# Mixture of experts: routing weights reach the partitions by transfers through DRAM, and the second products trail the first by 7 to 14 units

## The diff under test

The spread products, `sel`, the three-part split and `weight_ps` are gone. The weights are transposed in fp32, copied by ScalarE to `rows`, stored to DRAM, and each expert's row is loaded back into all 128 partitions (two rows into 64 each where two experts share a unit) of one of 4 or 6 buffers `wide`. The turn of a block now comes within that same block, 7, 3, 5 or 3 units in (L0 to L3), and the logits of the next block two units later. The second product of unit u follows the first products of unit u + LAG, with LAG 14, 7, 9 and 7. The products of gate and up are held in LAG + 2 buffers, and `out_ps` has two buffers. The first products of a stage no longer wait for the first block's weights.

```diff
-    LINKS = {"L0": 13, "L1": 12, "L2": 25, "L3": 11}[kind]
-    LOGITS_AT = 0
-    PER_UNIT = -(-STEPS // (NT - 3))
-    TURN_AT = NT - 1
+    LINKS = {"L0": 9, "L1": 8, "L2": 21, "L3": 7}[kind]
+    TURN_AT = {"L0": 7, "L1": 3, "L2": 5, "L3": 3}[kind]
+    LOGITS_AT = TURN_AT + 2
+    PER_UNIT = -(-STEPS // (NT - 4))
+    LAG = TURN_AT + (7 if kind == "L0" else 4)
+    HELD = LAG + 2
+    WIDE = 4 if F >= 128 else 6
+    PARTS_OF_WIDE = max(1, 128 // F)
...
-        weight_ps = ps("weight_ps", [128, 2, TB])
-        out_ps = ps("out_ps", [128, TB])
+        out_ps = ps("out_ps", [128, 2, TB])
         route_ps = ps("route_ps", [128, TB])
-        gated = sb("gated", [128, 2, TB])
-        hid1 = sb("hid1", [128, 2, TB]) if glu else None
+        gated = sb("gated", [128, 2 if glu else HELD, TB])
+        hid1 = sb("hid1", [128, HELD, TB]) if glu else None
         hid = sb("hid", [128, 2, TB])
-        wT = sb("wT", [96, 2, TB], BF16)
-        wT32 = sb("wT32", [96, 2, TB]) if has_down_bias else None
-        lg, rt, rw, rest = (sb(n, [128, SUB, E]) for n in ("lg", "rt", "rw", "rest"))
+        rows = sb("rows", [E, 2, TB])
+        wide_rows = sb("wide", [128, WIDE, TB])
+        in_dram = nc.dram_tensor(f"{name}_in_dram", (2, E, TB), F32, kind="Internal").ap()
...
+        def last_unit(k):
+
+            b, e = divmod(k, per_block)
+            return b * NT + NT - n_routed + e * per_expert + per_expert - 1
+
+        def weighed(u):
+
+            b, n = divmod(u, NT)
+            return b * n_routed + max(0, n + 1 - (NT - n_routed))
...
+        def turned_at(u):
+
+            b, n = divmod(u, NT)
+            return b if n == TURN_AT else None
+
+        def logits_at(u):
+
+            b, n = divmod(u - LOGITS_AT, NT)
+            return b + 1 if n == 0 and 0 <= b < NTB - 1 else None
+
+        def routing_at(u):
+            return logits_at(u - 1) if u else None
+
+        @block.sync
+        def _(sp):
+            for k in range(NTB * per_block):
+                b, e = divmod(k, per_block)
+                if e == 0:
+                    sp.wait_ge(s.taken, b + 1)
+                    sp.dma_start(in_dram[b % 2], rows[:, b % 2, :]).then_inc(s.stored, 16)
+                    sp.wait_ge(s.stored, 16 * (b + 1))
+                if k >= WIDE:
+                    sp.wait_ge(s.hid, weighed(last_unit(k - WIDE)))
+                size = 128 // PARTS_OF_WIDE
+                for n in range(PARTS_OF_WIDE):
+                    sp.dma_start(wide_rows[n * size:(n + 1) * size, k % WIDE, :],
+                                 in_dram[b % 2, PARTS_OF_WIDE * e + n].partition_broadcast(size)).then_inc(
+                                     wide_done[k % WIDE], 16)
...
-                    mm = nc.tensor.matmul(route_ps[0:96, q * 128:(q + 1) * 128],
-                                          parts[:, q].rearrange("p n e -> p (n e)"), ident_bf[:], start=True, stop=True)
-                mm.then_inc(s.wt_ps, 1)
+                    mm = nc.tensor.transpose(route_ps[0:E, q * 128:(q + 1) * 128], rw[:, q, :], ident[:])
+                mm.then_inc(s.turned, 1)
...
-            def spread(u):
-                b, n, tile = place(u)
-                if not is_spread(u):
-                    return
-                k = spreads(u) - 1
-                pe.wait_ge(s.wt, b + 1)
-                if k >= 2:
-                    earlier = u - 1 - per_expert
-                    pe.wait_ge(s.hid, earlier + 1 if per_expert > 1 else u - 1)
-                nc.tensor.matmul(weight_ps[:, k % 2, :], sel[:, tile // per_expert, :], wT[:, b % 2, :], start=True,
-                                 stop=True).then_inc(s.wps, 1)
 
             def down(u):
                 b, n, tile = place(u)
-                rows = shared if tile < 0 else 128
                 if n == 0:
-                    if b:
-                        pe.wait_ge(s.out_read, b)
+                    if b >= 2:
+                        pe.wait_ge(s.out_read, b - 1)
                     if has_down_bias:
-                        pe.wait_ge(s.wt, b + 1)
-                        nc.tensor.matmul(out_ps[:], bd[:], wT32[:, b % 2, :], start=True, stop=False)
-                pe.wait_ge(s.hid, u + 1)
-                mm = nc.tensor.matmul(out_ps[:], sd[:] if tile < 0 else wd[:, tile, :], hid[0:rows, u % 2, :],
+                        pe.wait_ge(s.taken, b + 1)
+                        nc.tensor.matmul(out_ps[:, b % 2, :], bd[:], rows[:, b % 2, :], start=True, stop=False)
+                if tile < 0:
+                    pe.wait_ge(s.hid1, u + 1)
+                else:
+                    pe.wait_ge(s.hid, weighed(u))
...
-                b, n, _ = place(u)
                 project(u)
-                if n == LOGITS_AT and b + 1 < NTB and u:
-                    logits(b + 1)
-                if u == 1:
-                    turn(0)
-                    spread(0)
-                    if LOGITS_AT == 0:
-                        logits(1)
-                if u >= 2:
-                    down(u - 2)
-                if n == TURN_AT and b + 1 < NTB:
-                    turn(b + 1)
-                if u:
-                    spread(u)
-            down(UNITS - 2)
-            down(UNITS - 1)
+                if turned_at(u) is not None:
+                    turn(turned_at(u))
+                if logits_at(u) is not None:
+                    logits(logits_at(u))
+                if u >= LAG:
+                    down(u - LAG)
+            for u in range(UNITS - LAG, UNITS):
+                down(u)
...
+                act.wait_ge(s.turned, b + 1)
                 if b >= 2:
-                    act.wait_ge(s.out, (b - 1) * NT)
-                if has_down_bias:
-                    nc.scalar.activation(wT32[:, b % 2, :], route_ps[0:96, :], ACT.Copy)
-                nc.scalar.activation(wT[:, b % 2, :], route_ps[0:96, :], ACT.Copy).then_inc(s.wt, 1)
+                    act.wait_ge(s.stored, 16 * (b - 1))
+                    act.wait_ge(s.out, (b - 2) * NT + 1)
+                nc.scalar.activation(rows[:, b % 2, :], route_ps[0:E, :], ACT.Copy).then_inc(s.taken, 1)
...
+                    V.tensor_scalar(rw[:], rw[:], 2.5, None, ALU.mult).then_inc(s.weights, 1)
                 assert links[0] == (b + 1) * LINKS, (kind, links[0])
...
+            def gate_up(u):
                 b, n, tile = place(u)
-                rows = shared if tile < 0 else 128
+                part = shared if tile < 0 else 128
                 dve.wait_ge(s.gated, u + 1)
+                dve.wait_ge(s.up, u + 1)
+                if u >= HELD and place(u - HELD)[2] < 0:
+                    dve.wait_ge(s.out, u - HELD + 1)
...
+            def weigh(u):
+                b, n, tile = place(u)
+                if tile < 0:
+                    return
+                dve.wait_ge(s.hid1 if glu else s.gated, u + 1)
                 if u >= 2:
                     dve.wait_ge(s.out, u - 1)
-                value = gated
-                if glu:
-                    dve.wait_ge(s.up, u + 1)
-                    bias = 0.0
-                    if tile < 0 and shared_bias:
-                        bias = bsb[0:rows, :]
-                    elif tile >= 0 and has_bias:
-                        bias = bb[:, tile:tile + 1]
-                    to = hid if tile < 0 else hid1
-                    V.scalar_tensor_tensor(out=to[0:rows, u % 2, :], in0=up_ps[0:rows, u % 2, :], scalar=bias,
-                                           in1=gated[0:rows, u % 2, :], op0=ALU.add, op1=ALU.mult).then_inc(s.hid1, 1)
-                    dve.wait_ge(s.hid1, u + 1)
-                    if tile < 0:
-                        dve.sem_inc(s.hid, 1)
-                        return
-                    value = hid1
-                k = spreads(u)
-                dve.wait_ge(s.wps, k)
-                V.tensor_tensor(hid[:, u % 2, :], value[:, u % 2, :], weight_ps[:, (k - 1) % 2, :],
+                k = spread(u)
+                dve.wait_ge(wide_done[k % WIDE], 16 * PARTS_OF_WIDE * (k // WIDE + 1))
+                value = hid1 if glu else gated
+                V.tensor_tensor(hid[:, u % 2, :], value[:, u % HELD, :], wide_rows[:, k % WIDE, :],
                                 ALU.mult).then_inc(s.hid, 1)
...
+            for u in range(UNITS + LAG - 1):
+                if u < UNITS and routing_at(u) is not None:
+                    steps = routing(routing_at(u))
+                if glu and u < UNITS:
+                    gate_up(u)
+                if u >= LAG - 1:
+                    weigh(u - LAG + 1)
+                if u >= LAG + 2 and (u - LAG - 2) % NT == NT - 1:
+                    add_output((u - LAG - 2) // NT)
+                for _ in range(PER_UNIT if turned_at(u + 2) is None else STEPS):
+                    next(steps, None)
...
```

More of the change, by code:

```diff
@@ L252, in moe_setup @@
     n_routed = E * F // 128
-    n_sel = min(E, n_routed)
     has_bias, has_down_bias = w.get("bias_a") is not None, w.get("down_bias") is not None
@@ L265, in moe_setup @@
```

(135 more changed lines are left out.)

6 lines of the change are left out of this document (2 added, 4 removed).

## What the kernel has to compute

```python
logits = x @ Wr (+ br)                    # tokens x E
w = top-k of softmax or sigmoid(logits)   # tokens x E, zero outside the top k
for e in range(E):
    L0:       h = relu(x @ W1[e] + b1[e])
    L1 to L3: h = silu(x @ Wg[e] + bg[e]) * (x @ Wu[e] + bu[e])
    out += w[:, e] * (h @ Wd[e] + bd[e])
L1 to L3: out += shared expert(x), not weighted
```

## Baseline

| | before |
|---|---|
| median of 3 runs | 9347.06 us (9336.45 to 9350.65) |
| the profiled execution | 9333.3 us, span 9331.6 us |
| mean granted TensorE clock | 0.917 |
| PE busy | 7811.5 us, 84% |
| DVE busy | 5853.5 us, 63% |
| ACT busy | 4528.7 us, 49% |
| DMA | 148.28 MB, 16 GB/s |
| busy PE, stretch 1716:2205 (first L0 MoE) | 477.07 of 489 us, DVE 202.74 |
| busy PE, stretch 8914:9324 (last L3 MoE) | 403.60 of 410 us, DVE 223.11 |
| one turn (four bfloat16 products) | 0.39 us of PE |
| one fp32 multiply by the weights on DVE | 0.69 us |

### One profiled run, no edit

How to read it: one execution, slowest core, us unless ns; L and a number is a source line. 1 busy time by engine, 2 the same in 40 slices (tenths; PEclk the granted TensorE clock), 3 DMA queues, 4 the chain that set the end, 5 groups by cost and what they waited for, 6 DMA issues and landing times. The chain is left out here.

```text
span 9331.6 us, 113480 instructions
## 1 busy us (share of the span) xinstructions
PE 7811.5 (84%) x40468; PEld 3444.7 (37%) x40468; DVE 5853.5 (63%) x9610; ACT 4528.7 (49%) x5720; POOL 433.0 (5%) x629
## 2 busy tenths in 40 slices
PE   6666888898688889769886867888888799997999
PEld 4442222444322234346542433322234333442344
DVE  6756888343588844439854544589966666553455
ACT  7874777433377743443334323357762455433232
POOL 0000000000000000001100000000000111100000
PEclk8777999999799999879998988989999799998999
DMA  0001000000100000002100000110000100000000
GB/s 11 1 1 46 15 18 8 19 0 2 43 18 15 11 19 1 1 29 68 51 9 2 9 2 10 26 28 18 16 9 3 49 21 15 15 0 1 0 15 9
DMA packets 168946, 148.28 MB, mean 16 GB/s; under 512 B 97392, under 2 KB 132528, under 8 KB 167152
## 3 DMA queue, kind: packets, MB, share of 16 engines
q1 hardware_dynamic: 168432, 141.48, 5.3%
HBM read 112.30 MB, written 27.53 MB: 15 GB/s over the span
## 5 line engine op out<-in xcount | busy, mean ns | idle before, releaser
L1235 DVE TENSOR_REDUCE a_halves<-a_ring 128x1 f32<-128x512 f32 (+3 forms) x3840 | 2311.8, 656 | 393.4 <-PE a_ring L1074 278.6
L1219 ACT ACTIVATE a_prob<-a_s_ps 128x1024 f32<-128x1024 f32 (+3 forms) x1920 | 1810.5, 980 | 825.6 <-PE a_s_ps L1111 820.4
L510 ACT ACTIVATE m_gated<-m_gate_ps,m_ba 128x512 f32<-128x512 f32 x896 | 615.2, 687 | 1329.5 <-PE m_gate_ps L427 1243.0
L1074 PE MATMUL a_ring<-a_ks,a_qs 51*128 51x512 bf16 (+3 forms) x3840 | 1070.1, 385 | 186.2 <-DVE a_halves L1235 160.4
L457 PE MATMUL m_out_ps<-m_hid,m_wd 128*128 128x512 f32 x2048 | 1051.4, 595 | 3.5 <-DVE m_hid L659 3.5
L1127 PE MATMUL a_o_ps<-a_prob,v 128*9 128x512 f32 (+3 forms) x7680 | 979.5, 592 | 2.9 <-ACT a_prob L1219 1.4
L1111 PE MATMUL a_s_ps<-a_qs,a_ks 51*128 51x512 bf16 (+3 forms) x3840 | 741.9, 379 | 117.9 <-ACT a_qs L1197 56.4
L659 DVE TENSOR_TENSOR m_hid<-m_gated,m_weight_ps 128x512 f32<-128x512 f32 x512 | 351.9, 688 | 559.2 <-PE m_out_ps L457 360.5
L650 DVE SCALAR_TENSOR_TENSOR m_hid<-m_up_ps,m_bb,m_gated 128x512 f32<-128x512 f32 x384 | 288.2, 751 | 466.7 <-PE m_out_ps L457 461.2
L457 PEld LDWEIGHTS m_out_ps<-m_hid,m_wd 128*128 128x128 f32 x2048 | 385.9, 191 | 479.0 <-issue 449.4
L1111 PEld LDWEIGHTS a_s_ps<-a_qs,a_ks 51*128 51x128 bf16 x3840 | 184.9, 93 | 996.1 <-ACT a_prob L1219 621.6
(11 more groups left out here) (483 smaller groups left out, 10414.2 us busy)
## 6 DMA issues: line engine op xcount, KB each, us to landing
s_cn<-c_rows SPq DMA_DIRECT2D x64, 512.0 KB, 3.6
heads<-i_part SPq DMA_DIRECT2D x192, 128.0 KB, 1.7
a_qs<-heads SPq DMA_DIRECT2D x768, 32.0 KB
a_ks<-heads SPq DMA_DIRECT2D x768, 32.0 KB
m_wa<-in_L_ffn_W SPq DMA_DIRECT2D x2, 2048.0 KB
m_wd<-in_L_ffn_W SPq DMA_DIRECT2D x2, 2048.0 KB
x<-in_L_attn_a_x SPq DMA_DIRECT2D x1, 2048.0 KB, 7.4
a_qs<-a_zero_bf SPq DMA_DIRECT2D x128, 12.0 KB
```

The source lines that it names most:

```text
L510: nc.scalar.activation(gated[0:rows, u % 2, :], gate_ps[0:rows, u % 2, :], ACT.Silu if glu else ACT.Relu, bias=bias).then_inc(s.gated, 1)
L1074: mm = nc.tensor.matmul(ring[:, (use + i) % 3, 0:keys], qs[rows, g, pair, q * 128:(q + 1) * 128], ks[rows, g, pair, kh * TB:kh * TB + keys ...
L1219: nc.scalar.activation(prob[:, step % 4, 2 * pair:2 * pair + 2, off:TB], s_ps[:, use % 2, :, off:TB], ACT.Exp, scale=SCALE).then_inc(s.s_r ...
L1235: V.reduce_max(halves[:, q // 4, j * 4 + q % 4, kh:kh + 1], ring[:, use % 3, 0:keys], AX.X).then_inc(s.ring_read, 1)
```

## On the chip

The edit saved 1.8% of the run time.

The kernel after the change takes 9174.88 us (median of 4 runs, 9173.22 to 9176.45) against 9347.06 us: ratio 0.9818, 95% interval 0.9806 to 0.9829, so 172 us less. The forecast was 9165 us.

What follows compares the result with a forecast made beforehand. TensorE was taken to set the pace in the eight MoE stages, busy 97 to 98%. Terms -135 - 64 - 15 - 20 + 42 + 10 = -182 us gave about 9165 us, range 9090 to 9245.

Steps and rivals of the forecast that it cites:

- the trip through DRAM: Store and broadcast of weight rows run on idle queues, with four to six buffers running ahead; no time was charged.
- the waits that vanish: TensorE's waits in the MoE stages: 64 us at block ends, 15 at stage heads, 20 for slack and clock.
- 640 spread products: TensorE in the MoE stages: each spread product costs 0.21 us, so removing 640 saves 135 us.
- second output buffer: At the block's end: two output buffers remove TensorE's waits of 40.2 and 23.8 us, 64 us in all.
- L2's long routing steps: On VectorE in L2: they stand between first products and weighing, which may cost 10 us.
- The turn in fp32: Weight transpose on TensorE: about 1.05 us in place of 0.39, adding 42 us over 64 blocks.
- stage heads: Start of each stage: first products no longer stand behind the weights' turn; an estimated 15 us saved over eight stages.
- slack and clock: Around the turn: a full block's slack, and fewer pauses leave the clock high; 20 us saved for both.
- The strongest way to slower: First row of each block: turn, copy, store and load taking 4 us more would lose 256 us, giving about 9420 us.
- the length of one unit (2.79 us): DRAM transfers: 512 KB landed in 3.6 us, so 256 KB should need less than one unit.

## Looking back

### Why the forecast was right, and which of its terms were not

The forecast was 9165 us and the kernel took 9174.88. The main cause was named rightly and the trip through DRAM was rightly taken as hidden. That the total came within 10 us is luck: the waits that vanish were overstated by 44 us, and the price of the turn by 28.

**Main cause: TensorE no longer makes 640 spread products.** In the MoE stages TensorE had hardly any room: outside L2 it waited for 1 to 5% of a stage before the change. A start-to-start distance of 0.22 us belonged to each spread, 143 us over the 640 by the trace (the forecast said 0.21 and 135). With all but 16 of them taken out of the kernel before, as the only edit, it ran 112 us faster; put back as idle products into the kernel after the change, they cost 116 us. So this is about two thirds of the 172 us, and TensorE's time for the products is the cause, since nobody reads the idle ones. Both are less than 143. In the kernel before, without the spreads, TensorE's waits grew by 26 us, half of it for the buffers of the up product in L2. With the idle products the waits were 5 us shorter and all other products together 19 us cheaper, at a granted clock of 0.979 and 0.986 in the L2 stages in place of 0.971 and 0.964, and of 1.000 in both L3 stages in place of 0.991 and 0.995.

**The wait at each block's end went, but not through the second output buffer.** The forecast gave 64 us to this buffer. The 64 us of waits for the addition to `x` did vanish. With one output buffer in the changed kernel, and the addition at its old place in VectorE's order, the time stayed at 9166.3 us (ratio 0.9824 against 0.9818) and the wait for `x` was 10.7 us. With the old buffer and lag, but the routing started three units later, the waits for `x` fell to 20.9 us. So the wait had come from what VectorE did ahead of the addition, of which the runs show 1.1 us of routing steps per block as the larger part (43 of the 64 us). In the changed kernel with one buffer, L1's addition starts 2.06 us after the start of the block's last second product, against 3.62 before: the gate-up product no longer waits for that product, and no weighing (VectorE's multiplication by the routing weights) stands in between. This last part is read from the timelines; no run takes it alone.

**The stalls given back in L2 were undersized.** The forecast took 10 us for L2's long routing steps. TensorE's waits for weighed values rose from 3.5 to 44.2 us, 41.6 of them in L2. Without L2's last ranking (three VectorE operations of 1.22 us per block, left out) the kernel took 9116.37 us, 46 us less, 44 of them in the two L2 stages. Not all of that is new: 7 us are from the heads of the L2 stages, where TensorE waited for the first block's routing before the change too (13.6 us, now 11.4), and some from the granted clock of these stages, which rose from 0.971 and 0.964 to 0.992 and 0.984. The forecast saw that these steps stand between first products and weighing. By the code a weighing now comes in VectorE's order only one unit ahead of its second product, where it was two before; that this is what makes the steps cost more than before is not shown, as no run changes it alone.

**The turn in fp32 was oversized.** The forecast took 1.05 us for it, from eight instructions of ordinary fp32 products, in place of 0.39, and so 42 us. Both are durations, whose tails overlap the next product; from start to start the eight cost 0.98 us. The turn before the change, and after it:

```profile
1950.88 0.39 PE L417 MATMUL m_route_ps<-m_ident_bf,m_parts 128*96 128x128 bf16 x4
...
1951.10 1.08 PE L427 MATMUL m_gate_ps<-hm,m_wa 128*128 128x512 f32 x2
```

```profile
1717.61 0.60 PE L434 MATMUL m_route_ps<-m_ident,m_rw 128*8 128x128 f32 x4
...
1718.04 1.88 PE L443 MATMUL m_gate_ps<-hm,m_wa 128*128 128x512 f32 x4
```

From start to start that is 0.22 us before and 0.43 us after, some 14 us more over 64 blocks, not 42. The fp32 turn is four instructions and not eight, because the kernel asks for a transpose and not for an ordinary product, and each costs about what one of the eight does (0.11 against 0.12 us). The Trainium skill, page "TensorE: Matmul & The Clock Gate", section Terms, says that the transpose mode of trn2 is four times faster for fp32. The trace agrees in direction only: 0.43 us for the four transposes against 0.98 us for ordinary fp32 work over the same columns is a factor of about 2.2.

Together, in microseconds over the eight stages:

| term | forecast | by the traces |
|---|---|---|
| 640 spread products, start to start | -135 | -143 |
| TensorE's waits (block ends, stage heads, slack and clock, L2's steps) | -64 - 15 - 20 + 10 = -89 | 101.4 to 56.9 = -44.5 |
| the turn in fp32 | +42 | about +14 |
| sum | -182 | -173.5; the stages show -174.6 |

Of the forecast's 15 us for stage heads, 6 are seen (17.4 to 11.4 us of waits); of its 20 us for slack around the turn and for the clock, 9.1 us are a wait for ScalarE's copy of the last turn that is gone. The mean granted clock of the whole program did not rise (0.917 and 0.916).

**The trip through DRAM was hidden, as forecast, and the lag is what hides it.** The strongest way to slower was a first row that comes late at each block. In the first stage the turn starts at 1717.61 and the first weighing at 1723.73, 6.1 us later:

```profile
1718.39 0.57 ACT L495 ACTIVATE m_rows<-m_route_ps 8x512 f32<-8x512 f32 x1
...
1718.99 0.29 SPq L408 DMA_DIRECT2D m_in_dram<-m_rows  x1
...
1720.46 1.75 SPq L414 DMA_DIRECT2D m_wide<-m_in_dram  x4
...
1723.73 0.69 DVE L651 TENSOR_TENSOR m_hid<-m_gated,m_wide 128x512 f32<-128x512 f32 x1 [1.42 <-DMA m_wide<-m_in_dram]
```

VectorE waited 4.7 us in all for the rows of 1024 weighings. With the lag cut to two units behind the turn it waited 124.2 us and the kernel took 9247.03 us, 85 us more. So what the long lag buys is room for this trip; without it half of the gain is lost. The transfers of 128 KB landed in 3.0 us and those of 256 KB in 3.3 us. The forecast had put the latter under the length of one unit (2.79 us), which was wrong but cost nothing behind the lag. By the Trainium skill, page "DMA: Bandwidth & Descriptors", section "Anatomy of one DMA", about 2.0 us of a transfer is fixed whatever its size, and its formula gives an estimate of 2.3 us for 128 KB; it is fitted on another issuing path, and the measured 3.0 us decides.

### What to carry to other kernels

Where the matrix engine is busy without gaps, replicating a row by a product costs its full start-to-start time, and a transfer through DRAM does it at hardly any cost if the consumer can be put behind the whole trip (6 us here) and the producer's values can be held that long. Before giving a wait to a missing buffer, read what the other engine does just ahead of the step that ends the wait: here it was mostly routing work in the wrong place, and the second buffer was worth nothing that the times show. Price a small product by the distance to the next start and not by its duration, which counted the turn at about twice its cost. Moving such work needs its deadline checked at each stage: three units later was right for three layers and cost the fourth 61 us.

### What the runs showed of the hardware

An fp32 transpose of 128 rows takes TensorE 0.11 us from start to start, four instructions for four transposes, while an fp32 product shows as two instructions; the bfloat16 products of the old turn took 0.06 us each. After TensorE had stood idle for 6.6 us at the head of an L2 stage, its granted clock was at the lower level (0.50, which is 1.2 GHz) for 6.8 us, and the two products in that time cost 1.87 and 1.64 us from start to start in place of 0.86. Weighing from SBUF takes VectorE as long as from PSUM (0.68 and 0.69 us for 128x512 fp32). Spreading a row of DRAM to 64 or 128 partitions lands in 3.0 or 3.3 us, so twice the size costs a tenth more.
